# A graph network kernel: set-up reordered, the branch moved ahead of the last half turn, and aggregation sweeps kept whole

**Profiler page.** How to read it: one execution, slowest core, us unless ns; L and a number is a source line. 1 busy time by engine, 2 the same in 40 slices (tenths; PEclk the granted TensorE clock), 3 DMA queues, 4 the chain that set the end, 5 groups by cost and what they waited for, 6 DMA issues and landing times.

```text
span 338.9 us, 8129 instructions
## 1 busy us (share of the span) xinstructions
PE 305.5 (90%) x3024; PEld 239.7 (71%) x3024; DVE 219.6 (65%) x452; ACT 150.0 (44%) x327; POOL 43.6 (13%) x88
## 2 busy tenths in 40 slices
PE   4898798999999999999999969979999999999840
PEld 1445676999999899999999955656666666666630
DVE  5674458479999999999999434355444324444583
ACT  1114335287678647757776736322212211111430
POOL 5485001010111001101110000311011000000001
PEclk9955759599999979999999969999999999999995
DMA  3067212323454333435443000000000000000022
GB/s 88 15 128 179 66 54 77 95 64 100 121 137 114 92 114 110 110 112 141 112 121 108 9 0 2 0 0 2 0 0 1 2 1 2 0 0 2 0 54 46
DMA packets 24626, 20.17 MB, mean 59 GB/s; under 512 B 9723, under 2 KB 23606, under 8 KB 24589
## 3 DMA queue, kind: packets, MB, share of 16 engines
q1 hardware_dynamic: 19919, 14.95, 16.6%
q0 software_dynamic: 2176, 4.06, 4.2%
q10 hardware_dynamic: 2494, 0.65, 1.1%
HBM read 18.83 MB, written 0.80 MB: 58 GB/s over the span
## 4 chain that ended last, share of the span: by engine, by line
PE 76%; DVE 16%; ACT 4%; issue 3%; ACTq 0%; DVEq 0%
PE PS L1263 16%; PE PS L1362 16%; PE PS L1272 11%; PE PS L1224 10%; PE PS L1403 6%; PE PS L1407 4%; DVE work L704 2%; PE PS L1251 2%; DVE rdeg L704 2%; PE PS L1418 2%; PE PS L1151 2%; DVE work L769 2%; PE PS L1392 2%; DVE work L508 1%; DVE work L714 1%
## 5 line engine op out<-in xcount | busy, mean ns | idle before, releaser
L1037 ACT ACTIVATE big<-PS 128x500 f16<-128x500 f32 (+2 forms) x163 | 83.3, 571 | 49.3 <-PE PS L1224 49.1
L1263 PE MATMUL PS<-work 128*64 128x25 f32 x1000 | 70.0, 222 | 0.4 <-DVE work L714 0.4
L1362 PE MATMUL PS<-big,work 125*128 125x500 f16 (+1 forms) x350 | 70.1, 353 | 0.0
L1263 PEld LDWEIGHTS PS<-work 128*64 128x64 f32 x1000 | 64.8, 143 | 6.6 <-issue 1.6
L704 DVE TENSOR_TENSOR work<-rdeg 128x2016 bf16<-128x2016 bf16 (+1 forms) x50 | 62.5, 1267 | 1.5
L1362 PEld LDWEIGHTS PS<-big,work 125*128 125x128 f16 x350 | 32.1, 97 | 32.6 <-issue 1.4
L1272 PE MATMUL PS<-work,big 125*125 125x129 f16 x625 | 44.5, 231 | 0.0
L1272 PEld LDWEIGHTS PS<-work,big 125*125 125x125 f16 x625 | 42.6, 147 | 0.0
L1224 PE MATMUL PS<-work 128*128 128x125 bf16 x424 | 33.1, 224 | 2.2 <-DVE work L704 2.2
L822 DVE TENSOR_TENSOR work<-work,PS 125x256 f32<-125x256 f32 (+1 forms) x14 | 5.5, 392 | 44.8 <-ACT work L1116 44.7
L704 DVE TENSOR_TENSOR rdeg<-rdeg 128x2016 bf16<-128x2016 bf16 (+1 forms) x26 | 30.5, 1172 | 1.8
(11 more groups left out here) (189 smaller groups left out, 293.3 us busy)
## 6 DMA issues: line engine op xcount, KB each, us to landing
work<-in_edge_attr SPq DMA_DIRECT2D x101, 128.0 KB, 2.2
work<-in_edge_attr POOLq DMA_DIRECT2D x24, 128.0 KB, 2.9
out<-work SPq DMA_DIRECT2D x1, 500.0 KB
X<-in_x ACTq DMA_DIRECT2D x1, 406.2 KB
X<-in_x SPq DMA_DIRECT2D x1, 375.0 KB
out<-work SPq DMA_DIRECT2D x1, 250.0 KB
big<-in_dst SPq DMA_DIRECT2D x1, 207.5 KB
big<-in_L_gnn_W_ih SPq DMA_DIRECT2D x2, 96.0 KB
```

The costliest lines, as they stand in the source:

```text
L1037: act.activation(a3_unit(it, u, n), bank(UBANK[(it * SU + u) % 5], n * P).rearrange("p (g s d) -> p s g d", g=n, d=GD), ACT.Copy).then_inc ...
L1263: ins = mm(PS[H:128, 5, s * SD:(s + 1) * SD], ering[:, s, c, :], one_e[:, s, c, :], start=(c == 0), stop=(c == SC - 1))
L1362: ins = mm(bank(S % 2, w), parts[S // NT][0:P, s, :], a3_tile(t, s)[0:P], start=(s == 0), stop=(s == NB - 1))
```

**Old kernel.**

- time, median of 3 runs: 339.77 us (339.5 to 341.49)
- the profiled execution's own time: 340.62 us
- its span: 338.9 us
- PE busy: 305.5 us (90%)
- DVE busy: 219.6 us (65%)
- ACT busy: 150.0 us (44%)
- chain that ended last: PE 76%, DVE 16%, ACT 4%, issue 3%
- PE busy, 50 to 175 us: 122.18 of 125 us
- PE busy, 190 to 200 us: 7.06 of 10 us
- PE busy, 220 to 230 us: 7.77 of 10 us
- granted TensorE clock, 20 to 30 us: 0.50
- granted TensorE clock, 30 to 40 us: 0.66
- granted TensorE clock, 40 to 50 us: 0.51

**Reference program.**

```python
def reference(x, src, dst, edge_attr_64, L0_gnn_W, ...):
    # both segment sums run over dst (sorted), N = 3125 nodes, E = 53125 edges, H = 64
    h = x @ L0_gnn_W.T
    x = _layernorm(x + segment_sum(h[src], dst) / cnt)            # x + the mean over neighbours
    deg, h, x1 = segment_sum(1, dst), x, x
    for t in range(2):
        msg_in = concatenate([h[dst], h[src], e], axis=1)
        a = msg_in @ W_msg[t] + b_msg[t]
        act = where(deg > 0, segment_sum(a, dst) / max(deg, 1), act)
        h = _gru_cell(act, h, W_ih[t], W_hh[t], b_ih[t], b_hh[t])
    return _layernorm(x1 + h)

def _gru_cell(x, h, W_ih, W_hh, b_ih, b_hh):
    xr, xz, xn = split(x @ W_ih + b_ih);  hr, hz, hn = split(h @ W_hh + b_hh)
    r, z = sigmoid(xr + hr), sigmoid(xz + hz)
    n = tanh(xn + r * hn)
    return (1 - z) * n + z * h
```

**Modification.** Set-up: the first memset of VectorE is split, so that TensorE's warming matmuls wait only for its first 630 columns; the message weights are transposed ahead of the second batch of finds, and both weight products run back to back in banks of their own, ahead of the first codes; the last two finds and their pointers move behind the first codes; x is loaded right behind the weights on its two queues; x and y tiles move forward in the first turn.
Branch: the flag is read ahead of the last half turn, which exists twice now. On the usual path it is written out by hand (`last_turn`), with the parts and transposes of the first round between its pieces.
Rounds: every sweep is one run of 25 matmuls, except around the border between the rounds; VectorE forms the mean of the next tile ahead of the GRU arithmetic of the present one; the copy of the transposed result comes one tile later on ScalarE.

```diff
@@ -50,12 +50,16 @@
 MID = 1562.0
 LATE = 19750
 WINDOWS = (0, 5, 1, 2, 3, 4)
-FOUND = (0, 1, 2, 3, 4, 7)
-UBANK = (0, 1, 2, 3, 6)
+FOUND = (0, 1, 2, 3, 0, 1)
+UBANK = (2, 3, 6, 0, 1)
...
 EDGE_STEPS = SS * ITS + LS
+LAST = ITS * SU
+SLOT = SC * 64
+RING = 8 * 128 + 10 * 128 + SS * SC * SD + NB * 65
+EARLY = 16
...
+        take = carve(work, RING + 5 * SLOT)
+        parts_early = take(EARLY * 2 * H, f16).rearrange("p (b f) -> p b f", f=2 * H)
+        rest = take(4 * H).rearrange("p (b f) -> p b f", b=4)
+
+        def parts(k, first, end):
+
+            if k:
+                return parts_1[:, first:end, :]
+            if end <= EARLY:
+                return parts_early[:, first:end, :]
+            return parts_rest[:, first - EARLY:end - EARLY, :]
...
+            sp.dma_start(X0[0:P, 0:XHALF, :], x.rearrange("(b p) f -> p b f", p=P)[:, 0:XHALF, :]).then_inc(x_in[0], 16)
...
             sp.wait_ge(estart_ready, 1)
             load_windows(0, 0, SS_SP, False)
             with sp.Fori(1, ITS) as it:
@@ -505,7 +520,8 @@
             MAGIC = 12582912.0
-            v.memset(yparts_flat, 1.0).then_inc(yone_ready, 1)
+            v.memset(yparts_flat[:, 0:WARM + 130], 1.0).then_inc(yone_ready, 1)
+            ch.add(v.memset(yparts_flat[:, WARM + 130:], 1.0))
             dve.wait_ge(dst_in, 32)
             ch.done(v.tensor_copy(dst_f[0:P, :], dst_i[0:P, :]))
             dve.wait_ge(rows_set, 4)
@@ -549,7 +565,7 @@
             count(3)
             pointers(1, 3)
             dve.wait_ge(est_t, 1)
-            v.tensor_copy(estart_i[0:1, :], bank(0)[0:1, 0:NS]).then_inc(estart_ready, 1)
+            v.tensor_copy(estart_i[0:1, :], bank(1)[0:1, 0:NS]).then_inc(estart_ready, 1)
             def low_codes(j):
...
             high_codes(slice(0, 1), 1)
-            count(4)
-            count(5)
-            pointers(3, 5)
...
-                if (0, 3) <= at <= (1, 3):
-                    y_rest(6 * it + i - 3)
-                if at == (0, 5):
+                    count(4)
+                if at == (0, 2):
+                    count(5)
+                    pointers(3, 5)
+                if (0, 1) <= at <= (1, 1):
+                    y_rest(6 * it + i - 1)
...
-                if t == NT - 2:
+                if gen and t == NT - 2:
                     mean(S + 1, t + 1, gen)
...
+                else:
+                    spread(1)
...
-                    if r == 0 and not gen:
-                        spread(1)
-                    mean(NT * (r + gen), 0, gen)
+                        mean(NT * (r + 1), 0, gen)
                     for t in range(NT):
+                        S = NT * r + t + 1
                         if r == 0 and t + 2 < NT and not gen:
                             spread(t + 2)
+                        if not gen and S < 2 * NT and S != NT:
+                            mean(S, S % NT, gen)
                         gru(r, t, gen)
-                        if t + 2 < NT:
+                        if gen and t + 2 < NT:
                             mean(NT * (r + gen) + t + 1, t + 1, gen)
                         if r == 0:
                             hand_over(1, H1, t, gen)
+                            if not gen and S == NT:
+                                mean(S, 0, gen)
...
-            build_step(ITS, LG, LS)
...
             def usual():
-                dve.wait_ge(unit_ready, UCREDIT + SU * ITS + LU)
+                checks(ITS, 0)
+                one_hots(ITS, 0, LG)
+                one_hots(ITS, 1, LG)
+                one_es(ITS, 0)
+                one_hots(ITS, 2, LG)
+                checks(ITS, 4)
+                dve.wait_ge(e_used, SS * ITS)
+                gcn_rest(0)
+                one_hots(ITS, 3, LG)
+                gcn_rest(1)
+                gcn_take(ITS - 1)
+                gcn_scale(ITS - 1)
+                gcn_rest(2)
+                gcn_rest(3)
+                gcn_take(ITS)
+                gcn_rest(4)
+                gcn_scale(ITS)
+                split_rn(slice(0, NB))
+                dve.wait_ge(unit_ready, UCREDIT + LAST + LU)
                 dve.wait_ge(e_used, EDGE_STEPS)
-                for t in range(NT):
-                    gcn_rest(t)
-                    if t == 0:
-                        gcn_take(ITS)
-                    if t == 1:
-                        gcn_scale(ITS)
-                        split_rn(slice(0, NB))
-                    if t == 3:
-                        spread(0)
+                spread(0)
+                gcn_rest(5)
+                gcn_rest(6)
...
+            act.dma_start(X0[0:P, XHALF:NB, :], x.rearrange("(b p) f -> p b f", p=P)[:, XHALF:NB, :]).then_inc(x_in[1], 16)
...
             weights(0)
-            act.wait_ge(kwin0_in, 2 * 16)
-            act.dma_start(X0[0:P, XHALF:NB, :], x.rearrange("(b p) f -> p b f", p=P)[:, XHALF:NB, :]).then_inc(x_in[1], 16)
-            for k in range(2):
+            weights(1)
+
+            def first_codes(k):
+
                 act.wait_ge(win_t, k + 1)
-                act.activation(codes[:, 0:P, k, :], bank(k, P).unsqueeze(2).to_broadcast([128, P, 2]), ACT.Copy
+                act.activation(codes[:, 0:P, k, :], bank(2 + k, P).unsqueeze(2).to_broadcast([128, P, 2]), ACT.Copy
                                ).then_inc(codes_twice, 1)
-            weights(1)
...
                     unit(it, u, min(4, ng - 4 * u))
-                    for t in range(NT):
-                        if (it, u) == ((0, 3), (0, 5), (0, 7), (0, 9), (0, 12), (1, 1), (1, 3))[t]:
+                    if (it, u) == (0, 3):
+                        x_back(2)
+                    for t in range(1, NT):
+                        if (it, u) == (0, (1, 3, 5, 7, 9, 12)[t - 1]):
                             y_high(t)
-                    if it == 0 and u in (1, 5, 9, 12):
-                        x_back((1, 5, 9, 12).index(u))
...
-            def hand_over(k, t, gen):
+            def high_part(t):
+
+                blks = blocks_of(t)
+                act.activation(parts(0, blks[0], blks[-1] + 1)[0:P, :, 0:H], X0[0:P, blks[0]:blks[-1] + 1, :], ACT.Copy
+                               ).then_inc(h_ready, 1)
+
+            def low_part(k, t):
+
                 T, blks = NT * k + t, blocks_of(t)
-                n, w, sl = len(blks), len(blks) * P, slice(blks[0], blks[-1] + 1)
-                if not gen:
-                    act.wait_ge(rest_ready, T + 1)
-                    a.activation(parts[k][0:P, sl, H:2 * H], rest[0:P, 0:n, :], ACT.Copy,
-                                 scale=LO).then_inc(rest_used, 1)
+                act.wait_ge(rest_ready, T + 1)
+                act.activation(parts(k, blks[0], blks[-1] + 1)[0:P, :, H:2 * H], rest[0:P, 0:len(blks), :], ACT.Copy,
+                               scale=LO).then_inc(rest_used, 1)
+
+            def own_back(k, t, gen):
+
+                T, w = NT * k + t, len(blocks_of(t)) * P
                 act.wait_ge(ht_ready, T + 1)
-                a.activation(HE[0:H, TILE * t:TILE * t + w], bank(6, w, H), ACT.Copy).then_inc(he_ready, 1)
+                act.activation(HE[0:H, TILE * t:TILE * t + w], bank(6 if k or gen else 4, w, H), ACT.Copy
+                               ).then_inc(he_ready, 1)
+
+            def spread(t):
+
+                w = len(blocks_of(t)) * P
+                act.wait_ge(spread_ready, t + 1)
+                act.activation(rdeg[:, TILE * t:TILE * t + w], bank(7, w), ACT.Copy).then_inc(rdeg_ready, 1)
+
+            def last_turn():
+
+                act.wait_ge(e_used, SS * ITS)
+                gcn_std(ITS - 2)
+                unit(ITS, 0, 4)
+                unit(ITS, 1, 4)
+                high_part(0)
+                own_back(0, 0, False)
+                unit(ITS, 2, 4)
+                unit(ITS, 3, 4)
+                low_part(0, 0)
+                high_part(1)
+                own_back(0, 1, False)
+                gcn_norm(ITS - 2)
+                unit(ITS, 4, 4)
+                unit(ITS, 5, 4)
+                unit(ITS, 6, LG - 24)
+                low_part(0, 1)
+                high_part(2)
+                edge_sums(ITS, LS)
+                gcn_std(ITS - 1)
+                low_part(0, 2)
+                own_back(0, 2, False)
+                high_part(3)
+                gcn_norm(ITS - 1)
+                low_part(0, 3)
+                own_back(0, 3, False)
+                high_part(4)
+                gcn_std(ITS)
+                low_part(0, 4)
+                own_back(0, 4, False)
+                act.wait_ge(h0_ready, ITS)
+                high_part(5)
+                gcn_norm(ITS)
+                low_part(0, 5)
+                spread(0)
+                own_back(0, 5, False)
+                act.wait_ge(h0_ready, ITS + 1)
+                high_part(6)
+                low_part(0, 6)
+                own_back(0, 6, False)
...
+                            low_part(1, t)
+                        if 1 <= G <= NT and not gen:
+                            own_back(1, G - 1, gen)
```

(235 more changed lines are left out.)

64 lines of the change are left out of this document (30 added, 34 removed).

**Outcome.** Change in run time: -4.6%.

The changed kernel takes 323.88 us in the median (322.73 to 325.63), the kernel before 339.63 us beside it (338.1 to 341.49): a ratio of 0.9538, 95% interval 0.9468 to 0.9609. The profiled execution has a span of 323.1 us, against 338.9 us: 15.8 us less.

A forecast was written before the change was run, and what follows sets the result against it. The prediction took TensorE to bound the kernel nearly everywhere; set-up 4, border 5, rounds 3 and the mean's move 0.5 us sum to 12.5 us, giving 327.3 us. It predicted 327.5 us, range 320.5 to 333.5.

The forecast's parts named there:

- the term of the set-up: Set-up: without the waits, and with x and y tiles drawn into gaps, an estimated 4 us less.
- The border: Between turns and rounds: the 4.03 us gap and slow matmuls behind it go, less some wait left: 5 us.
- The rounds: Rounds: a whole sweep ahead of each hand-over covers most of the hand-over (3.6 us) and gate (1.1 us) waits: 3 us.
- The tail: Tail on VectorE: moving the mean ahead of the GRU arithmetic takes out another 0.5 us or so.
- The strongest counter-argument: Set-up: codes, edge loads, one-hots 6 us or more late, clock longer at half: near 344 us; slower by over 1%: 0.02.

**Why the prediction held in its range and was wrong in two of its terms.**

The forecast was 12.5 us less, from four terms: 4 us in the set-up, 5 us at the border between the turns and the rounds, 3 us in the rounds, 0.5 us in the tail. The profiled spans differ by 15.8 us. Measured term by term at the same matmuls of both traces: 9.8 us by the start of turn 2, 0.5 us of it lost again in the turns, 5.3 us at the border, 0.8 us in the rounds, 0.5 us in the tail. That the whole came within 3.3 us of the forecast is in part luck: the set-up gave 5.8 us more than its term and the rounds 2.2 us less, and these two errors have opposite signs.

**Main cause: the second weight product no longer stands behind the first codes.** The reordered set-up gained 9.8 of the 15.8 us, and most of that hangs on this one move. In the kernel before TensorE ran it from 21.96 to 27.14 us, with the first codes already transposed and everything of the first turn waiting behind it. The changed kernel runs it from 16.14 to about 19.1 us, while the first code windows (pieces of the sorted edge list) are still being fetched (landed at 19.5 us), that is in time in which TensorE has nothing else to do. With that one product put back behind the codes, and with it the x tile that stood between them, all else as changed, the kernel took 332.47 us instead of 323.88 us, and turn 2 (the third pass of the adjacency build, the first point at which both kernels have done the same work) started 8.7 us later, of the 9.8 us that the set-up had gained; all its other changes together gained 1.1 us without this one. In the other direction, with the products ahead (and the new warming and order of the finds) but x loaded and used at its old places, turn 2 started 5.2 us earlier than in the kernel before. So the move is worth up to 5.2 us without early x and 8.7 us with it.

**Why 9.8 and not 4 us: the term of the set-up was mis-sized.** The forecast read the distance from the first weight product to the edge windows (12.4 us) and took 4 us for waits and gaps. It missed that a product of 5.2 us moved wholly off the path, and what that does to the clock behind it. With the product put back, TensorE idles 6.26 us ahead of the codes, and the product behind them takes 5.0 us at the half clock (1.2 GHz) instead of 3.0 us at full clock (2.4 GHz); the first x tile follows 8.1 us later than in the changed kernel (28.98 against 20.86 us): 5.0 us for the product, 1.35 us of waiting for its copy, and the rest for the x tile's lost place between the codes. The Trainium skill, page "TensorE: Matmul & The Clock Gate", section "Why this matters for your kernels", has waits between bursts of matmuls as what takes the clock down to half. The trace agrees only in part: the granted clock is 0.50 through the wait of 6.26 us and the product behind it, but it fell at 14.75 us, at the start of that wait, and it was 0.50 behind the changed kernel's wait of 1.49 us too.

**Through what it gains: faster matmuls, not less waiting, and how much of that is the clock's own doing stays open.** Up to turn 2 TensorE was idle for 12.0 us before and 11.9 us after, and busy for 60.9 us before and 51.3 us after. The two weight products took 10.0 us before and 5.9 us after, and all other matmuls together 5.5 us less, with nothing but two warming matmuls taken away. From 35 to 75 us TensorE was granted 0.76 of full speed before and 0.96 after. Warming is not what does it: with the warming matmuls cut both products ran at half clock (4.8 and 5.1 us) in their new place, and the kernel took 325.98 us, 2.1 us more; the products lost 4 us to the clock, and half of that fell into the wait for the windows. (Against the kernel before on the same chip it lost 1.5%, more than 2.1 us.) But its clock from 35 to 75 us was 0.96 again. With the product put back it was 0.87, and 0.50 from 20 to 35 us, where the changed kernel had 0.67. Nor is putting the product back the mirror of the change: it left TensorE idle for 7.5 us more and busy for 1.1 us more up to turn 2, as it laid bare a wait for the windows that the first product, later and slower, had filled in the kernel before. So the order of the work and the clock changed together, and how much the better clock of turns 0 and 1 gives by itself no run shows. Three profiled executions with the same changed set-up reached turn 2 at 63.13, 64.69 and 65.00 us, with clocks of 0.96, 0.91 and 0.83 from 35 to 75 us; so up to 1.9 us of the 9.8 us may be the luck of one execution. The set-up part alone gained 9.0 us by the profiled spans and 6.1 us by medians on one chip.

**Early x: needed, and with a price that the forecast did not see.** The forecast counted early x only as filling gaps. With x loaded late again the last fetch of the first windows took 3.38 us instead of 7.33 us, and the windows were ready 4 us earlier; but TensorE then waited 11.15 us for x and the kernel took 330.23 us, 6.3 us more. That kernel keeps the x tile between the two codes; with late x and the old order of x and y tiles it took 328.85 us, 5.0 us more. So early x gains more than the collision costs. The Trainium skill, page "DMA: Bandwidth & Descriptors", section "Queues, rings and completion order", says that each DMA engine takes turns between the queues that have work for it. The 3.38 against 7.33 us for the same fetch fit that; no trace here shows the turns themselves.

The gains of the two parts depend on each other: undoing the product's move costs 8.7 us at turn 2, undoing early x costs 6.0 us there (69.16 against 63.13), and both together are more than the whole of 9.8 us. With the product ahead and x late TensorE waits 6.2 us for x (11.15 us where the x tile stands between the codes); with early x and the product behind the codes the x tiles stand behind that product.

**The border: mechanism and size were right.** The forecast read a gap of 4.03 us and a slow stretch behind it, and took 5 us; 5.3 us were gained. The last aggregation of 25 matmuls, which took 2.71 us behind the gap, takes 1.48 us, since the sweeps of the first tiles now run while VectorE and ScalarE normalize. This rests on the two traces and on the kernel with the set-up part alone, whose border, rounds and tail are the old ones: its 25 matmuls took 2.72 us there, and its span was 6.8 us longer than the changed kernel's. No run changed the border alone. In two points the forecast's reading was off, and they about cancel: TensorE's own idle time in the gap of the chain was 2.94 us and not 4.03, as matmuls on the edge features ran 1.1 us into it, and the slow matmuls behind it cost 2.8 us and not 2.0 (busy time at the border 27.57 against 24.74 us). The earlier branch shows in the chain of waits only as 0.10 us of issue ahead of the half turn.

**The rounds: the mechanism was half seen, and the size was wrong (3 us forecast, 0.8 us measured).** The waits for the hand-over (3.6 us in total) did go, and TensorE's idle time fell from 3.61 to 0.10 us: from the first gate products to those of the sixth tile the changed kernel needs 2.8 us less. But whole sweeps (all 25 matmuls of an aggregation in one run) also put 15 matmuls of 0.21 us, 3.2 us, ahead of the last full gate products, from which the tail on VectorE starts; in the kernel before they ran behind these, beside the tail. The step that failed was to sum the waits and not to ask what now stands ahead of the end. With that one sweep split again, and its mean behind the GRU arithmetic, the stretch from the sixth tile to the end took 74.7 us instead of 77.2 us. The whole kernel took 322.19 us (320.04 to 323.92) against 323.88 us, which by itself doesn't decide; the stretch does.

**The tail** gained 0.5 us, as forecast, as the mean that cost 0.6 us with its issue there moved off the chain.

**The strongest counter-argument** was that codes and edge pointers come later and the clock stays down. The first did happen by 2 us (windows landed at 19.5 us instead of 17.5 us) and the edge loads cost TensorE a wait of 1.0 us; the second did not (0.67 instead of 0.50 from 20 to 35 us, 0.96 instead of 0.76 from 35 to 75 us).

**What to carry to other kernels.**

Work that depends on nothing yet to come belongs in front of the first wait of its engine, not behind it: the product of 3 us that moved there fitted into the wait for the windows. Then compare busy and idle time up to the same matmul before and after: here the idle time stayed and the busy time fell, which a list of waits doesn't show. Work that fills a wait needs its own data early, even where that load slows the very fetch that is being waited for; weigh both durations from the trace. Removing waits in a steady stretch by doing more ahead of each step is only worth what is not put ahead of the last step, from which the tail starts.

**What the runs showed of the hardware that was not expected.**

An indirect fetch of the first windows took 3.06 to 3.38 us alone and 7.33 to 7.53 us with two loads of x (375 and 406 KB) in flight. And one kernel's executions differ by what clock they happen to be granted: the kernel before took 334.73 us at a mean granted clock of 0.945 and 338.7 us at 0.926 on the same chip, so that effects below 1% had to be read between two points of a trace. The granted clock ahead of its first change is not to be trusted: without warming the profile reads 1.00 up to 31.5 us, while the weight products take 4.8 and 5.1 us, as at 0.50, and not 3 us.
